# Splits of the small heads on GpSimd, experts found by striking out, first loads, last block and order of fills changed

## The edit

The three operations of each split move from VectorE to GpSimd. The two best experts are found by two `match_replace` operations, which put zero in place of the two largest gates, and one subtraction, in place of indices, a conversion and four comparisons. The first loads are issued from two queues, each with a semaphore of its own, and TensorE no longer waits for all of them at once; some constants are set later or by another engine. In the last item the second half of C's experts is summed by VectorE straight from PSUM, and the final sum and the store go by halves of the rows. The planner's durations are changed with this, and a fill that VectorE drains is planned no earlier than `LEAD` (2.0 us) ahead of the work that VectorE has in line.

```diff
@@ planner
-HOP, OUT = .07, .18
+HOP, OUT, LEAD = .07, .18, 2.0
...
+        if (s, b) == ("C", BATCH - 1) and k > 1:
+            p.fill("DVE", 0, s, "moe", b, k, 1.02, 1.3, [("ACT", s, "ln", b, 0)], [("DVE", s, "gx", b, last)])
+            continue
...
-    p.job("DVE", s, "sp", b, 0, busy, source)
-    p.job("SP", s, "sw", b, 0, .4 * writes, ("DVE", s, "sp", b, 0), ("SP", s, "sr", b - 1, 1))
+    p.job("POOL", s, "sp", b, 0, busy, source)
+    p.job("SP", s, "sw", b, 0, .4 * writes, ("POOL", s, "sp", b, 0), ("SP", s, "sr", b - 1, 1))
...
-    plan_gate(p, "F", b, (1.2, .9, 1.1))
-    plan_stack(p, "F", b, 1.85, 6, ("ACT", "F", "qk", b, 0), ("F", "e8"))
+    plan_gate(p, "F", b, (1.2, .95))
+    plan_stack(p, "F", b, 3.9, 6, ("ACT", "F", "qk", b, 0), ("F", "e8"))
...
-    plan_stack(p, "K", b, 1.85, 3, ("ACT", "K", "kk", b, 0), ("B", "e8"))
+    plan_stack(p, "K", b, 3.9, 3, ("ACT", "K", "kk", b, 0), ("B", "e8"))
...
-    plan_stack(p, "B", b, 1.35, 3, ("DVE", "B", "qk", b, 0), ("B", "e8"))
+    plan_stack(p, "B", b, 2.2, 3, ("DVE", "B", "qk", b, 0), ("B", "e8"))
...
-    plan_gate(p, "C", b, (1.2, .9, .9, 1.6))
+    plan_gate(p, "C", b, (1.2, .75, 1.6))
...
+                    if drain[0] == "DVE":
+                        start = max(start, free["DVE"] + line - LEAD - jobs[key][0])
...
+        if e in ("PE", "DVE") and p.drain.get(fill) == "DVE":
+            line += jobs["DVE", *fill][0] * (1 if e == "PE" else -1)
@@ sync engine and scalar engine: the first loads
-            load_x(0)
             load_ctx("X", 0)
+            engine.dma_start(wkX[:], a["wkX"]).then_inc(w_keys, 16)
+            engine.dma_start(wvx[:], a["wvx"]).then_inc(w_values, 16)
             for dst, src in first:
                 engine.dma_start(dst, src).then_inc(w_first, 16)
...
-            act.wait_ge(w_first, W_FIRST)
-            nc.scalar.activation(gates[:], graw[:], ACT.Tanh).then_inc(tanh_done, 1)
+            engine.dma_start(xin[:], a["x"][0:1].rearrange("o (t p) n -> p (o t) n", p=P)).then_inc(S["X"]["xin"], 16)
+            engine.dma_start(ident[:], a["ident"]).then_inc(w_ident, 16)
+            engine.dma_start(wqX[:], a["wqX"]).then_inc(w_queries, 16)
@@ tensor engine
-            pe.wait_ge(w_first, W_FIRST)
@@ vector engine
-                    for t in range(QT):
-                        last = nc.vector.max_index(tix[s][:, t, :], top[s][:, t, :], pr[s][:, t, :])
-                    link(s, last)
-                    link(s, nc.vector.tensor_copy(tif[s][:], tix[s][:]))
-                elif k == 2:
-                    for t in range(QT):
-                        for to, j in ((w0, 0), (w1, 1)):
-                            last = nc.vector.scalar_tensor_tensor(out=to[s][:, t, :], in0=iota[:], scalar=tif[s][:, t, j:j + 1],
-                                                                  in1=pr[s][:, t, :], op0=ALU.is_equal, op1=ALU.mult)
+                    link(s, nc.vector.memset(top[s][:, :, 2:8], -1.0))
+                    for t in range(QT):
+                        last = nc.vector.match_replace(w0[s][:, t, :], top[s][:, t, :], pr[s][:, t, :], 0.0)
                     link(s, last)
...
-                if name == "sp":
-                    dve.wait_ge(*is_done(s, "kk" if s == "K" else "qk", b))
-                    link(s, nc.vector.tensor_tensor(qk[s][:], qk[s][:], parts[s][:, 0, :], ALU.subtract))
-                    link(s, nc.vector.tensor_copy(parts[s][:, 1, :], qk[s][:]))
-                    nc.vector.tensor_tensor(parts[s][:, 2, :], qk[s][:], parts[s][:, 1, :], ALU.subtract).then_inc(S[s]["split"], 1)
-                    continue
...
+                    if (s, b, t) == ("C", BATCH - 1, 1):
+                        for e in range(4):
+                            expert, gate = ps[:, e * P:(e + 1) * P], w[s][:, t, 4 * f + e:4 * f + e + 1]
...
+                                ins = nc.vector.scalar_tensor_tensor(out=acc[s][:, t, :], in0=expert, scalar=gate,
+                                                                     in1=acc[s][:, t, :], op0=ALU.mult, op1=ALU.add)
@@ gpsimd
+                elif name == "sp":
+                    pool.wait_ge(*is_done(s, "kk" if s == "K" else "qk", b))
+                    link("X", engine.tensor_tensor(qk[s][:], qk[s][:], parts[s][:, 0, :], ALU.subtract))
+                    link("X", engine.tensor_copy(parts[s][:, 1, :], qk[s][:]))
+                    engine.tensor_tensor(parts[s][:, 2, :], qk[s][:], parts[s][:, 1, :], ALU.subtract).then_inc(S[s]["split"], 1)
```

More of the change, by code:

```diff
@@ L11 @@
 BF16 = mybir.dt.bfloat16
-U32 = mybir.dt.uint32
 P = 128
@@ L68, in plan_x @@
     plan_norm(p, "X", b, ("SP", "X", "xin", b, 0), [("PE", "X", "qp", b - 1, 0)])
-    p.job("POOL", "X", "xb", b, 0, .75, ("SP", "X", "xin", b, 0), ("DVE", "X", "out", b - 1, 0))
+    p.job("POOL", "X", "xb", b, 0, .75, ("SP", "X", "xin", b, 0), ("POOL", "X", "rs", b, 0), ("DVE", "X", "out", b - 1, 0))
     p.fill("ACT", 1, "X", "qp", b, 0, 1.85, 2.05, [("ACT", "X", "ln", b, 0)], [("PE", "X", "e", b - 1, 7), ("PE", "X", "mx", b - 1, 7)])
@@ L96, in plan_gate @@
     for k, us in enumerate(busy):
-        p.job("DVE", s, "gx", b, k, us, ("ACT", s, "gx", b, 0), ("DVE", s, "moe", b - 1, 3), ("POOL", s, "fin", b - 1, 0))
+        p.job("DVE", s, "gx", b, k, us, ("ACT", s, "gx", b, 0), ("DVE", s, "moe", b - 1, 3), ("POOL", s, "fin", b - 1, int(s == "C")), ("PE", s, "wT", b - 1, 0))
 def plan_moe(p, s, b, last, old):
@@ L102, in plan_moe @@
         freed = "POOL", s, "moe", b - (k < 2), (k - 2) % 4
+        if (s, b) == ("C", BATCH - 1) and k > 1:
+            p.fill("DVE", 0, s, "moe", b, k, 1.02, 1.3, [("ACT", s, "ln", b, 0)], [("DVE", s, "gx", b, last)])
+            continue
         p.fill("DVE", 0, s, "moe", b, k, 1.02, .69, [("ACT", s, "ln", b, 0)], [("DVE", s, "gx", b, last), freed])
         p.job("POOL", s, "moe", b, k, 1.65 if k % 2 else 1.2, ("DVE", s, "moe", b, k))
-    p.job("POOL", s, "fin", b, 0, 1.7, ("POOL", s, "moe", b, 3), old)
+    if s == "F":
+        p.job("POOL", s, "fin", b, 0, 1.7, ("POOL", s, "moe", b, 3), old)
+        return
+    for t in range(QT):
+        p.job("POOL", s, "fin", b, t, .95, ("DVE", s, "moe", b, 2 * t + 1), ("POOL", s, "moe", b, 2 * t + 1), old + (t,))
 def plan_stack(p, s, b, busy, writes, source, old):
-    p.job("DVE", s, "sp", b, 0, busy, source)
-    p.job("SP", s, "sw", b, 0, .4 * writes, ("DVE", s, "sp", b, 0), ("SP", s, "sr", b - 1, 1))
+    p.job("POOL", s, "sp", b, 0, busy, source)
+    p.job("SP", s, "sw", b, 0, .4 * writes, ("POOL", s, "sp", b, 0), ("SP", s, "sr", b - 1, 1))
     for k in range(2):
@@ L132, in plan_f @@
 def plan_f(p, b):
-    plan_norm(p, "F", b, ("DVE", "X", "out", b, 0), [("PE", "F", "moe", b - 1, 3)])
+    plan_norm(p, "F", b, ("DVE", "X", "out", b, 0), [("PE", "F", "moe", b - 1, 3), ("PE", "F", "v8", b - 1, 0)])
     p.fill("ACT", 0, "F", "qk", b, 0, 1.0, 1.95, [("ACT", "F", "ln", b, 0)], [("SP", "F", "sw", b - 1, 0)])
-    plan_gate(p, "F", b, (1.2, .9, 1.1))
-    plan_stack(p, "F", b, 1.85, 6, ("ACT", "F", "qk", b, 0), ("F", "e8"))
+    plan_gate(p, "F", b, (1.2, .95))
+    plan_stack(p, "F", b, 3.9, 6, ("ACT", "F", "qk", b, 0), ("F", "e8"))
     p.fill("DVE", 0, "F", "v8", b, 0, .62, .43, [("ACT", "F", "ln", b, 0)], [("PE", "F", "pv8", b - 1, 3)])
-    plan_moe(p, "F", b, 2, ("DVE", "F", "oT", b - 1, 1))
-    p.fill("DVE", 0, "F", "wT", b, 0, .3, .4, [("DVE", "F", "gx", b, 2)])
+    plan_moe(p, "F", b, 1, ("DVE", "F", "oT", b - 1, 1))
+    p.fill("DVE", 0, "F", "wT", b, 0, .3, .4, [("DVE", "F", "gx", b, 1)])
     p.fill("DVE", 0, "F", "wb", b, 0, .64, .49, [("DVE", "F", "wT", b, 0)], [("POOL", "F", "fin", b, 0)])
@@ L160, in plan_b @@
     p.fill("DVE", 0, "B", "aT", b, 0, .36, .43, [("DVE", "B", "oT", b, 1)], [("DVE", "B", "out8", b - 1, 0)])
-    p.fill("DVE", 0, "B", "out8", b, 0, .65, .49, [("DVE", "B", "aT", b, 0)], [("POOL", "B", "xb", b, 0), ("POOL", "C", "fin", b - 1, 0)])
+    p.fill("DVE", 0, "B", "out8", b, 0, .65, .49, [("DVE", "B", "aT", b, 0)], [("POOL", "B", "xb", b, 0), ("POOL", "C", "fin", b - 1, 1)])
 def plan_c(p, b):
     plan_norm(p, "C", b, ("DVE", "B", "out8", b, 0), [("PE", "C", "moe", b - 1, 3)])
-    plan_gate(p, "C", b, (1.2, .9, .9, 1.6))
-    plan_moe(p, "C", b, 3, ("SP", "C", "out", b - 1, 0))
-    p.job("SP", "C", "out", b, 0, .43, ("POOL", "C", "fin", b, 0))
+    plan_gate(p, "C", b, (1.2, .75, 1.6))
+    plan_moe(p, "C", b, 2, ("SP", "C", "out", b - 1))
+    for t in range(QT):
+        p.job("SP", "C", "out", b, t, .43, ("POOL", "C", "fin", b, t))
 def longest_ways(jobs):
@@ L215, in schedule @@
     over, before, order = {}, {}, {e: [] for e in free}
+    line = 0.
     for _ in range(len(jobs)):
@@ L272 @@
     "B": dict(mv=1, rstd=1, xh=1, xb=1, split=1, sw=3 * 16, sr0=2 * 16, sr1=2 * 16, mw=16, mr=32, pch=1, vch=6),
-    "C": dict(mv=1, rstd=1, xh=1, lg=1, eg=1, w=1, used=4, fin=1, out=16, pch=8, vch=15),
```

(88 more changed lines are left out.)

## What the kernel has to compute

```python
x = x + tanh(g_xattn[0]) * xattn0(layernorm(x), ctx)   # stage X: 8 heads of 64, 256 queries, 512 keys
x = x + tanh(g_ffn[0])   * ffn0(layernorm(x))          # stage F: self-attention, 16 heads of 8, 256 keys
                                                       #          + 8 experts, the two best, bias per expert
x = x + tanh(g_xattn[1]) * xattn1(layernorm(x), ctx)   # stages K (keys, values) and B: 16 heads of 8, 512 keys
x = x + tanh(g_ffn[1])   * ffn1(layernorm(x))          # stage C: 8 experts, the two best, renormalised
# x: (8, 256, 128), ctx: (8, 512, 96), all float32; every softmax is over all keys
gate = softmax(x @ W_gate + b_gate)
top_g, top_i = top_k(gate, 2)
combine = sum(one_hot(top_i, 8) * top_g[..., None], axis=2)
moe_out = einsum('bsef,bse->bsf', einsum('bsd,edf->bsef', x, W_experts) + b_experts, combine)
```

## Baseline

| what | value |
|---|---|
| median of three runs | 789.56 us |
| the profiled execution's own time | 783.87 us |
| its span | 782.0 us |
| TensorE busy (matmul) | 669.8 us, 86% |
| VectorE busy | 621.7 us, 79% |
| ScalarE busy | 373.4 us, 48% |
| GpSimd busy | 294.4 us, 38% |
| mean granted TensorE clock | 0.929 |
| chain that ended last | PE 56%, DVE 27%, ACT 9%, issue 3%, POOL 3%, DMA 1% |

### Its profile

How to read it: one execution, slowest core, us unless ns; L and a number is a source line. 1 busy time by engine, 2 the same in 40 slices (tenths; PEclk the granted TensorE clock), 3 DMA queues, 4 the chain that set the end, 5 groups by cost and what they waited for, 6 DMA issues and landing times.

```text
span 782.0 us, 13346 instructions
## 1 busy us (share of the span) xinstructions
PE 669.8 (86%) x5232; PEld 335.4 (43%) x5232; DVE 621.7 (79%) x1184; ACT 373.4 (48%) x482; POOL 294.4 (38%) x393
## 2 busy tenths in 40 slices
PE   4698999977998898989998999989988788966773
PEld 2353554532554454534544444535543433432331
DVE  0648587898797979888899999998998888849443
ACT  2363337324456645564456545574446355352350
POOL 6071651730453044414732364324632201510334
PEclk9799899995899999999999999999999969968696
DMA  6120202101101211012111211121111221021000
GB/s 174 60 82 17 82 5 81 36 29 48 45 23 40 72 62 63 33 38 82 52 39 39 92 48 64 33 72 58 43 53 55 77 86 40 18 84 40 10 8 7
DMA packets 45806, 40.83 MB, mean 52 GB/s; under 512 B 4840, under 2 KB 37552, under 8 KB 45744
## 3 DMA queue, kind: packets, MB, share of 16 engines
q1 hardware_dynamic: 45744, 39.98, 16.7%
HBM read 22.93 MB, written 17.04 MB: 51 GB/s over the span
## 4 chain that ended last, share of the span: by engine, by line
PE 56%; DVE 27%; ACT 9%; issue 3%; POOL 3%; DMA 1%; SPq 1%; POOLq 0%; DVEq 0%
PE psum L657 12%; DVE mx8B L902 7%; PE psum L613 6%; PE psum L569 5%; PE psum L577 5%; DVE mxA L825 4%; PE psum L539 3%; PE psum L645 3%; DVE mx8F L897 3%; PE psum L544 3%; ACT probB L723 3%; PE psum L626 3%; DVE rden L833 2%; ACT probF L723 2%; PE psum L564 2%
## 5 line engine op out<-in xcount | busy, mean ns | idle before, releaser
L902 DVE TENSOR_REDUCE mx8B<-psum 128x2 f32<-128x1024 f32 x128 | 154.8, 1219 | 23.0 <-PE psum L626 22.4
L723 ACT ACTIVATE probB<-psum 128x1024 f32<-128x1024 f32 x128 | 127.0, 1028 | 71.1 <-PE psum L645 70.2
L710 ACT ACTIVATE probX<-psum 128x1024 f32<-128x1024 f32 x64 | 65.6, 1024 | 90.6 <-PE psum L569 90.5
L963 POOL TENSOR_TENSOR prodC<-prodC 128x256 f32<-128x256 f32 x32 | 23.9, 748 | 161.2 <-DVE prodC L890 161.1
L897 DVE TENSOR_REDUCE mx8F<-psum 128x4 f32<-128x1024 f32 x64 | 77.1, 1218 | 6.0 <-PE psum L620 5.7
L825 DVE TENSOR_REDUCE mxA<-psum 128x2 f32<-128x1024 f32 x64 | 76.8, 1215 | 5.7 <-PE psum L551 5.3
L723 ACT ACTIVATE probF<-psum 128x1024 f32<-128x1024 f32 x64 | 64.9, 1027 | 30.5 <-PE psum L645 29.7
L955 POOL TENSOR_TENSOR psum_k<-probX 128x512 f32<-128x512 f32 x32 | 40.8, 1275 | 95.2 <-ACT probX L710 94.6
L657 PE MATMUL psum<-probB,v8B 128*32 128x256 f32 x1024 | 71.6, 427 | 4.4 <-ACT probB L723 3.8
L569 PE MATMUL psum<-qX,kX 64*128 64x256 f32 x512 | 69.9, 394 | 0.0
L833 DVE RECIPROCAL rden<-psum 128x256 f32<-128x256 f32 x32 | 55.9, 1748 | 14.6 <-PE psum L581 14.6
(11 more groups left out here) (194 smaller groups left out, 1157.3 us busy)
## 6 DMA issues: line engine op xcount, KB each, us to landing
k8B<-k_dK SPq DMA_DIRECT2D x32, 192.0 KB
k_dK<-partsK SPq DMA_DIRECT2D x8, 384.0 KB, 2.6
q8F<-q_dF SPq DMA_DIRECT2D x32, 96.0 KB
k8F<-k_dF SPq DMA_DIRECT2D x32, 96.0 KB
q8B<-q_dB SPq DMA_DIRECT2D x32, 96.0 KB
k_dK<-partsK SPq DMA_DIRECT2D x8, 256.0 KB, 2.9
cTX<-in_ctxT SPq DMA_DIRECT2D x8, 192.0 KB, 2.4
cTK<-in_ctxT SPq DMA_DIRECT2D x8, 192.0 KB, 2.9
```

Of the source, the lines that this page charges most:

```text
L710: nc.scalar.activation(prob[s][(8 * b + k) % SLOTS[s]][:], ps, ACT.Exp, scale=float(XD) ** -0.5).then_inc(done["ACT"], 1)
L723: nc.scalar.activation(prob[s][(units * b + k) % SLOTS[s]][:], ps, ACT.Exp, scale=float(D8) ** -0.5).then_inc(done["ACT"], 1)
L902: nc.vector.tensor_reduce(mx8[s][:, t, :].rearrange("p (i q) -> p i q", i=2)[:, :, p], ps.rearrange("p (i n) -> p i n", i=2), AX.X, ALU.ma ...
```

## Timing with the edit

Faster: a run takes 4.9% less time than it did.

The kernel after takes 749.26 us (median of four runs, 746.59 to 750.57), against 790.99 us for the kernel before in the same session. The ratio is 0.951, with a 95% interval of 0.946 to 0.956: about 42 us, or 4.9%, faster. That is twice the gain that was forecast.

What follows compares the result with a forecast made beforehand. TensorE and VectorE were taken to bind the middle together, with TensorE's idle time bounding the gain. Middle -14, slower splits +3, start -6 and end -3 gave -20 us, from 789.6 to 769 us, range 750 to 783.

Steps and rivals of the forecast that it cites:

- What binds the middle: Middle of the kernel: TensorE and VectorE bind together; TensorE's idle time, about 9 us in each 100, bounds the gain.
- The middle's term: From 100 to 600 us: a third of TensorE's 45 us of idle time comes back, 13 to 15 us.
- The splits alone: Whole kernel: splits leaving VectorE free 20.2 us for stage K and an estimated 30 us more for F and B.
- The choice of experts: VectorE's work: the shorter choice of experts takes off some 10 us.
- Cost of the slower splits: GpSimd split 3.9 us against VectorE's 2.5; hidden in the middle, costs about 3 us in the last item's F and B.
- The start: Kernel start: with loads of their own, keys start about 5 us earlier; 6 us saved in all.
- The end: Kernel end: halved final sum and two sums on VectorE save about 2 us, the shorter gate 1 us.
- The strongest way to the other side: Late GpSimd splits and sums, or held-back fills, starve TensorE: 3 us in each of 8 items, 795 us; slower: chance 0.04.

## Afterwards

### Why the gain was forecast and came out twice as large

The main cause of the measured 42 us is that TensorE, which binds the kernel, waits less, since VectorE had 52 us less to do and the planner no longer set TensorE's fills far ahead of it. Between the two traces, whose spans are 37.2 us apart, TensorE's idle time fell from 112.2 to 81.7 us, and its busy time by another 6.7 us. Summed by what ended them, its waits for VectorE fell from 60.1 to 48.2 us and those for ScalarE, whose work stayed the same, from 29.6 to 17.5. Two runs bear this out. In the kernel after, with every engine's jobs in the same order, the old choice of experts put back gave VectorE 14.1 us more to do and cost 16.1 us. In the kernel before, the splits on GpSimd and the planner's limit together gained 16.1 us. But some 15 us of the gain hang on the one order of jobs that the planner happened to find, which is luck as far as two neighbouring orders can tell: with one planner constant changed by 0.01 us up or down, and not one instruction changed, the kernel took 763.86 and 765.99 us instead of 749.26. Those two kernels are 3.2% and 2.9% faster than before, 24 to 26 us.

Point by point:

- **What binds the middle: right.** It was said that TensorE and VectorE bind together and that TensorE's idle time, some 9 us in 100, bounds the gain. Between the first and the last item's end of stage X the span fell by 28.0 us, inside the 45 us said to be possible.
- **The middle's term: the step that failed.** "I expect a third of it back, 13 to 15 us" was a guess at a share, and the middle gave 28.0 us: 18.1 us of idle time, somewhat more than a third of its 44.2 us, and 9.9 us of busy time, of which the sum had nothing. Two things were missing. The first is the clock: TensorE's busy time times its granted clock was 615 to 624 us in all eleven kernels traced, so a lower clock is paid in busy time. In the middle the clock rose from 0.96 to 0.98 and the busy time fell by 9.9 us. The second is the order: the forecast took no account that one order of the same work differs from another by 15 us.
- **The splits alone: the reasoning was too simple.** The sum let the freed VectorE time turn into time of the kernel. In the kernel before, with only the splits moved to GpSimd the kernel took 786.95 us against 789.43, no difference, though VectorE's busy time fell by 50 us: TensorE idled 9.1 us less in the trace, but ran at a median clock of 0.911 instead of 0.923, which by my estimate costs about as much. With only the planner's 2 us limit it took 794.67 us. With both it took 773.29 us, 16.1 faster. The limit was in the diff and was given no term of its own in the sum. The traces place this: between the first and the last item's end of stage X, moving the splits shortens the kernel by 18.4 us (kernel after) and 17.3 us (kernel before) where the limit stands, and lengthens it by 4.4 us where it does not; the limit shortens it by 20.8 and 20.6 us where the splits are on GpSimd, and lengthens it by 1.1 us where they are not. That the two need each other shows in both kernels; each of these pairs also differs in its order of jobs.
- **The choice of experts: under-sized.** It was put at 10 us of VectorE's work. Summed over their durations, the operations concerned took 33.3 us before and 17.3 after. The old ones put back into the kernel after added 14.1 us of busy time in the same order and 19.7 in an order of their own.
- **Cost of the slower splits: about the right size, for the wrong reason.** They were put at 3.9 us each by a GpSimd operation of equal width. One split of stage K takes 2.9 us (1155 + 609 + 1155 ns), against 2.5 on VectorE. The cost of 3 us was laid in the stretch after the last item's end of stage X. That stretch became 9.8 us shorter in all, but of the kernels that differ in the place of the splits (and in the order that follows from it) it is longer in each with the splits on GpSimd: 185.3 against 181.1 us in the kernel after, 197.1 against 195.1 in the kernel before, 201.9 against 199.0 in the kernel before with the limit. It is not the wait for late splits that was forecast: TensorE's idle time in it changed by 1.1, -2.6 and -1.3 us, its busy time by 3.1, 4.7 and 4.3, at a lower clock each time.
- **The start: wrong.** The keys' matmuls did start at 4.6 us instead of 10.4, as forecast. But TensorE then waited from 16.3 to 21.4 us for the second item's rows, and the clock was at 0.50 from 21 to 41 us. The first item left stage X at 67.9 us, against 67.3 before. The load of those rows was issued at 14.75 us, only 0.8 us earlier than before (15.57): it reuses the buffer `xin`, which GpSimd's sum `xbX` still reads, and GpSimd came to that sum at 13.94 us, behind its constants and two scalings, later than before (13.18). Giving the weights' loads semaphores of their own did nothing for that path.
- **The end: right.** From the last item's sum after stage B to the end it is 17.1 us instead of 20.6: 3.5 us, against 3 forecast.
- **The strongest way to the other side: half real.** It was said that late splits or a new order could starve TensorE and outweigh the rest. The kernel before with only the splits moved did lose what it gained, but by the clock: TensorE idled less, not more.

The wait at the start, line by line: the sum that frees the buffer, the load and the matmul that waits, in the kernel after, and then the same load in the kernel before.

```profile
13.94 0.72 POOL L982 TENSOR_TENSOR xbX<-xin,boX 128x256 f32<-128x256 f32 x1
14.75 0.38 SPq L451 DMA_DIRECT2D xin<-in_x  x1
...
21.44 0.66 PE L540 MATMUL psum<-ident,xhX 128*128 128x128 f32 x2 [5.18 <-DVE xhX L812]
```

```profile
15.57 0.38 SPq L443 DMA_DIRECT2D xin<-in_x  x1
```

This wait costs twice, as windows of the kernel after show:

```profile
16.00:18.00 2.00, 0.25 (x1) 0.00 (x0) 0.00 (x0) 1.53 (x2) 0.00 (x0) 1.00 1.02 248
18.00:20.00 2.00, 0.00 (x0) 0.00 (x0) 0.73 (x4) 0.00 (x0) 0.30 (x2) 1.00 0.15 32
20.00:22.00 2.00, 0.56 (x3) 0.59 (x4) 0.60 (x2) 0.00 (x0) 0.66 (x1) 0.51 0.00 0
22.00:24.00 2.00, 2.00 (x5) 0.33 (x4) 0.00 (x0) 0.47 (x2) 0.00 (x0) 0.50 0.00 0
24.00:31.00 7.00, 4.96 (x20) 1.71 (x18) 6.14 (x6) 1.17 (x2) 2.92 (x3) 0.50 0.27 94
31.00:41.20 10.20, 7.85 (x30) 4.77 (x28) 4.18 (x6) 2.05 (x2) 1.32 (x2) 0.53 0.34 110
```

TensorE does 0.25 and then 0 us of work in two windows of 2 us (first number after the length), and the clock, the third number from the right, is at half for the 20 us that follow. In the kernel before it was lowered too, to a mean of 0.54 from 30 to 40 us, but for half as long. The Trainium skill, "TensorE: Matmul & The Clock Gate", section "HAM oscillation — how this bites in real kernels", tells of waits for loads that re-throttle TensorE and make the work behind them slow; this trace agrees.

What stays open is the share of each part. In the kernel after, undoing the splits costs 13.2 us, undoing the limit 20.2 and undoing the choice of experts 19.8, each about as much as a mere reshuffle of the order (14.6 and 16.7). They add up to 53 us, more than the whole gain, so they cannot be read as the parts' worth. Only the choice of experts was also undone in an unchanged order, for 16.1 us. That the splits and the limit gain 16.1 us together in the kernel before is measured for one pair of orders; nothing shows how far the orders of before spread. Nor was the rest of the plan's edits (further dependencies, constants set elsewhere) tried alone.

### What to carry to other kernels

When a planner orders the work, edit one of its constants by a hair and time that before a difference is credited to a part: here two such edits moved the time by 2%, as much as each real part did. A part can also be undone with the planner's durations left alone, so that the order stays. Split the span of the binding engine into idle time and busy time times clock; time freed on a helper engine can be paid back in TensorE's clock, if TensorE is left with many short pauses. A load that starts early gains nothing where the next load still waits for a buffer that another engine frees as late as before.

### What the runs showed of the hardware

The granted clock fell with no pause of TensorE above 0.7 us: in the kernel before with the splits moved it went to 0.50 at 252 us, after TensorE had been busy 2.85 of the 4 us up to 250, and again at 262 us, after 1.51 and 1.44 of 2. The Trainium skill, "TensorE: Matmul & The Clock Gate", section "A second HAM failure mode: psum-queue depth-cycling", describes such short idle times between groups of matmuls as a cause of a clock that goes up and down; that trace agrees.

VectorE's short operations can be held up by GpSimd's. In the kernel after, the same two operations of 128x128 that form `xhB` took 1.84 us in one item and 0.60 in another:

```profile
594.47 1.15 POOL L972 TENSOR_TENSOR qkK<-qkK,partsK 128x512 f32<-128x512 f32 x1
594.53 1.84 DVE L812 TENSOR_SCALAR xhB<-xmid,mvB,rstdB 128x128 f32<-128x128 f32 x2
...
650.97 0.60 DVE L812 TENSOR_SCALAR xhB<-xmid,mvB,rstdB 128x128 f32<-128x128 f32 x2
```

In the first case a split's subtraction had started on GpSimd 0.06 us earlier, and the pair took 1.24 us longer than in the other item, about that operation's 1.15 us; in the second no GpSimd operation ran beside it. The group's mean rose from 631 ns before to 838 ns after, 3.3 us over the kernel. The Trainium skill, "SBUF — State Buffer", section "Who interferes with whom", says that the two engines share a pair of ports, which operations of VectorE such as `tensor_scalar` can take up, and that the one that issues first holds it for a whole instruction while the other is blocked; these lines agree.
